# GpSimd's normalisation and SyncE's first residual loads, moved to other places of the attention phase

## The chip, the core and the metric

The kernel runs on one core of one Trainium2 chip. The metric is the device time of one execution in microseconds; the median of three runs is given for the kernel before. The engines have their own instruction queues and run in order: TensorE (PE in the profile, its weight loads PEld), VectorE (DVE), ScalarE (ACT), GpSimd (POOL) and SyncE (SP). They wait for each other by semaphores. Loads and stores are issued by SyncE and ScalarE here.

## The reference

Criss-cross attention over x of 8 x 512 x 96 x 96 (batch, channel, row, column), float32:

```python
q = einsum('bchw,oc->bohw', x, Wq) + bq      # 64 channels
k = einsum('bchw,oc->bohw', x, Wk) + bk
v = einsum('bchw,oc->bohw', x, Wv) + bv      # 512 channels
eH = einsum('bchw,bcpw->bhwp', q, k)         # along the column, own position masked
eW = einsum('bchw,bchp->bhwp', q, k)         # along the row
att = softmax(concatenate([eH, eW], axis=3), axis=3)
attH, attW = att[..., :H], att[..., H:]
out = gamma * (einsum('bcpw,bhwp->bchw', v, attH) + einsum('bchp,bhwp->bchw', v, attW)) + x
```

## The kernel before

Every product is made from float16 halves (high and low parts, three matmuls each). Batches follow one another. While one batch is in attention, the projection (q, k, v) of the next one is interleaved with it, cut into 108 items: 36 blocks of 256 pixels, two items for v and one for q and k in each. A prologue projects the first batch; the last batch has no items beside it.

A batch's attention has three parts. First scores and exponentials of all strips (38 items go beside that part). Then 48 strip groups of four strips, 24 of columns and 24 of rows, are normalised and transposed. Then the products with v: 192 groups in the order of two passes over the channels (tp 0 and 1), in each pass 48 column groups and then 48 row groups; two groups (tt 0 and 1, two channel tiles) share a strip group, and this pair is called a position in the text. So there are a column phase and a row phase in each pass. 30 items lie beside each pass, 3.2 groups an item, and 10 items lie between the passes.

The steps that matter, by engine, each in the order of its own queue:

- **GpSimd** (block at L438). `low_qk` (L466) makes the low half of q and k of a block, once in three items; ScalarE's store of that block (`store_qk`, L571, wait at L572) waits for it. `reduce_xmax` (L461) is an all-reduce over partitions, run once a batch beside item 4 of the first pass, but for the last batch. `normalise(b, j)` (L479, L486) multiplies strip group j by its factor. `add_residual` (L490, L496) adds a chunk of x (tile xr, 128 x 768) to the accumulated output, once VectorE has added the row groups; 24 chunks a pass. In `batch` (L500) the strip groups 0 to 3 are normalised ahead of the first pass, and group i + 4 at position i of the first pass; `add_residual` stands behind it, two groups late.
- **TensorE**. `transpose_group(b, j)` (L1079, matmul L1084) waits for the normalised strip group; at position i of the first pass it takes group i + 2. `attend` (L1087, matmuls L1106 to L1108) makes the product of one group, waits for its v tile (v_in, four buffers) and for one of three output banks, which ScalarE (L662, columns, tt 0) and VectorE (L879, columns, tt 1; L892, rows) empty.
- **SyncE** (block at L321). For each group in order: `load_v` (L363, L368) once in two groups, four tiles ahead, when TensorE has left the buffer; the first three residual loads of a pass (`load_residual`, L379, L382); from group 6 of the row phase on, `store_chunk` (L373, L377), which waits for the residual add of that chunk, and right behind it the residual load three chunks later. There are three xr buffers. A wait in this queue holds all that stands behind it.
- **ScalarE** and **VectorE** evacuate the projections and split them in high and low halves; ScalarE also loads x for the projection (L558) and stores v and q/k.

The order around the change is written out by hand in `batch` of each engine. `groups_after(k, items)` (L311) tells which groups stand behind item k. HALF is 96 groups (a pass), NG is 24, TT is 2, XR is 3, AHEAD is 2.

Of the kernel before, what the change touches and what calls it, by code (L numbers as in the profile page):

```python
# [23 lines left out]
def criss_cross_attention(nc, x, wqkT, wvT, bqk, bv, gamma, out):  # L24
# [20 lines left out]
    NG = L // G  # L45
    NP = NG // 2
    PAIRS = 2 * NP
    TT = 2
    TP = CT // TT
    HALF = 2 * NG * TT  # L50
# [137 lines left out]
    with ExitStack() as ctx:  # L188
# [119 lines left out]
        def scan_at_pair(p):  # L308
            return range(p * SCAN // PAIRS, (p + 1) * SCAN // PAIRS)
# [12 lines left out]
        def _(sp):  # L322
# [16 lines left out]
            def load_next(batch, scan, c):  # L339

                sp.wait_ge(x_next_seen[c % NXT], scan * (SCAN // NXT) + c // NXT + 1)
                for w in range(0, SCW, SCW // 2):
                    sp.dma_start(
                        x_next[c % NXT][:, w:w + SCW // 2], x_scan[batch, :, c * SCW + w:c * SCW + w + SCW // 2]
                    ).then_inc(x_next_loaded[c % NXT], 16)
# [40 lines left out]
            def batch(b, items):  # L386
                load_qk(b)
                if items:
                    for c in range(NXT):
                        load_next((b + 2) % B, b + 1, c)  # L390
                for t in range(V_OUT):
                    wait_alone(sp, v_stored[t], (b + 1) * (ROUNDS["v"] * 16) + 16)
                wait_alone(sp, o_mm, b * GROUPS + ONE0)
                for n in range(VU):
                    load_v(b, n)
                for p in range(PAIRS):
                    if items:
                        for c in scan_at_pair(p):
                            if c + NXT < SCAN:
                                load_next((b + 2) % B, b + 1, c + NXT)  # L400
                for g in range(GROUPS):
                    tp, o, h, tt = group_at(g)
                    if tt and g // TT + VU < LOADS:
                        load_v(b, g // TT + VU)
                    if g % HALF == HALF // 2 - 1:
                        for n in range(XR):
                            load_residual(b, g // HALF * (TT * NCH) + n)
                    if g % HALF >= STORE_LAG:
                        tp, o, h, tt = group_at(g - STORE_LAG)
                        if o == ROW and h % 2:  # L410
                            store_chunk(b, g - STORE_LAG)
                            n = chunk_number(g - STORE_LAG) + XR
                            if n < (g // HALF + 1) * (TT * NCH):
                                load_residual(b, n)
                    if g % HALF == HALF - 1:
                        for last in range(g - STORE_LAG + 1, g + 1):
                            if group_at(last)[2] % 2:
                                store_chunk(b, last)
                                n = chunk_number(last) + XR
                                if n < (g // HALF + 1) * (TT * NCH):  # L420
                                    load_residual(b, n)
# [16 lines left out]
        @block.gpsimd  # L438
        def _(pool):
            pool.sem_inc(qk_ready, QK_READY0)  # L440
            pool.sem_inc(res_added, XR)
            nc.gpsimd.memset(ident[:, :], 0.0).then_inc(ident_zero, 1)
            nc.gpsimd.memset(diag_bf[:, :, :], 0.0).then_inc(ident_zero, 1)
            pool.wait_ge(ident_zero, 2)
            nc.gpsimd.affine_select(
                out=ident[:, :], in_=ident[:, :], compare_op=ALU.not_equal, fill=1.0, base=0,
                pattern=[[-1, L]], channel_multiplier=1,
            ).then_inc(consts_set, 1)
            nc.gpsimd.affine_select(
                out=diag_bf[:, :, :], in_=diag_bf[:, :, :], compare_op=ALU.not_equal, fill=MASKED, base=0,  # L450
                pattern=[[0, G], [-1, L]], channel_multiplier=1,
            ).then_inc(consts_set, 1)
            pool.wait_ge(consts_set, 2)
            nc.gpsimd.tensor_copy(ident_bf[:, :], ident[:, :]).then_inc(consts_set, 1)

            pool.wait_ge(consts_set, 3)
            pool.wait_ge(wmax_own_ready, 1)
            nc.gpsimd.partition_all_reduce(wmax[:, :], wmax_own[:, :], P, RMAX).then_inc(wmax_ready, 1)
            pool.wait_ge(wmax_ready, 1)

            def reduce_xmax(scan):  # L461
                wait_alone(pool, xmax_own_ready, scan + 1)
                nc.gpsimd.partition_all_reduce(xmax[:, :], xmax_own[:, :], P, RMAX).then_inc(xmax_ready, 1)
                wait_alone(pool, xmax_ready, scan + 1)

            def low_qk(m, n):  # L466
                pool.wait_ge(qk_hi_ready, m * NB + n + 1)
                nc.gpsimd.tensor_tensor(  # L468
                    qk_pair[n % 2][:, 1, :], qk_f32[:, :], qk_pair[n % 2][:, 0, :], ALU.subtract
                ).then_inc(qk_ready, 1)  # L470

            def item(m, i):
                n, sub = divmod(i, SUBS)
                if sub == 0 and n > 0:
                    low_qk(m, n - 1)
                if sub == PT and n == NB - 1:
                    low_qk(m, n)

            def normalise(b, j):  # L479
                o, h = strips_at(j)  # L480
                if j == 0:
                    wait_alone(pool, factors_ready, b + 1)
                if j == NG:
                    wait_alone(pool, factor_row_ready, b + 1)
                strips = prob[o][:, h * G:(h + 1) * G, :]
                nc.gpsimd.tensor_tensor(  # L486
                    strips, strips, factor[o][:, h * G:(h + 1) * G].unsqueeze(2).to_broadcast([L, G, L]), ALU.mult,
                ).then_inc(e_grp_ready, 1)

            def add_residual(b, g):  # L490
                tp, o, h, tt = group_at(g)
                px = slice(h // 2 * CH, (h // 2 + 1) * CH)
                pool.wait_ge(row_added, b * (GROUPS // 2) + row_number(g) + 1 + ONE0)
                n = chunk_number(g)
                pool.wait_ge(xr_loaded[n % XR], b * (CHUNKS // XR * 16) + (n // XR) * 16 + 16)
                nc.gpsimd.tensor_tensor(acc[tt][:, px], acc[tt][:, px], xr[n % XR][:, :], ALU.add).then_inc(  # L496
                    res_added, 1
                )

            def batch(b, items):  # L500
                LA = AHEAD + 2
                for k in range(HEAD):
                    if items:
                        item(b + 1, k)
                for p in range(NP):
                    if items:
                        item(b + 1, HEAD + p)
                for k in range(STATS):
                    if items:
                        item(b + 1, HEAD + NP + k)  # L510
                    if k == 4:
                        for j in range(2):
                            normalise(b, j)
                for j in range(2, LA):
                    normalise(b, j)
                for k in range(T_ITEMS if items else GROUPS):
                    if items:
                        item(b + 1, S_ITEMS + k)
                        if k == 4:
                            reduce_xmax(b + 2)  # L520
                    for g in groups_after(k, items):
                        tp, o, h, tt = group_at(g)
                        if tp == 0 and tt == 0 and g // TT + LA < 2 * NG:
                            normalise(b, g // TT + LA)
                        if g % HALF >= RES_LAG:
                            tp, o, h, tt = group_at(g - RES_LAG)
                            if o == ROW and h % 2:
                                add_residual(b, g - RES_LAG)
                        if g % HALF == HALF - 1:
                            for last in range(g - RES_LAG + 1, g + 1):  # L530
                                add_residual(b, last)

            reduce_xmax(0)
            for i in range(ITEMS):
                item(0, i)
                if i == PROLOGUE_SCAN + 2:
                    reduce_xmax(1)
            with pool.Fori(0, B - 1) as b:
                batch(b, True)
            batch(B - 1, False)  # L540
# [629 lines left out]
```

## Time and profile before

| | |
|---|---|
| median of three runs | 4430.83 us (4410.83 to 4435.36) |
| the profiled execution | 4432.19 us, of it the span of the profile 4430.4 us |
| TensorE matmuls busy | 3546.2 us (80%), mean granted clock 0.859 |
| VectorE, ScalarE, GpSimd busy | 2561.2, 1878.5, 1221.3 us (58%, 42%, 28%) |
| DMA | 1179.38 MB, mean 266 GB/s over the span |
| GpSimd normalise (L486) | 384 instructions, 159.0 us (columns) and 154.9 us (rows) |
| GpSimd residual add (L496) | 384 instructions, 714.5 us, 815.9 us idle ahead of them |

The page is of one execution. Busy time is summed over the span; an engine that is idle costs nothing unless another one waits for it. A wait is put down to what ended it. The granted clock is TensorE's, as a share of full speed. The DMA share is the mean busy share of the 16 DMA engines and can exceed 1 a little, since a packet's time counts from its start to its end.

### The profile page before, as it was taken

The numbers are of one execution on the slowest core, as the hardware profiler recorded it, in microseconds if no ns is written. First come the engines' busy times: TensorE is split into PE (matmuls) and PEld (weight loads), VectorE is DVE, ScalarE is ACT, GpSimd is POOL, SyncE is SP. The second block draws the span as 40 slices with busy tenths as digits, with TensorE's granted clock in tenths as the row PEclk, the third lists the DMA queues.
The fourth block names the chain that finished last, engine by engine and source line by source line (L and its number), as shares of the span: only waits on it lengthen the run. The fifth ranks groups of instructions, "written<-read, shape, count | busy, mean of one in ns | idle before, by whom it ended". The sixth has DMA issues, their size and how long they took to land.

```text
span 4430.4 us, 97049 instructions
## 1 busy us (share of the span) xinstructions
PE 3546.2 (80%) x33624; PEld 2449.1 (55%) x33624; DVE 2561.2 (58%) x3802; ACT 1878.5 (42%) x3852; POOL 1221.3 (28%) x1075
## 2 busy tenths in 40 slices
PE   3987888778887887878878788877888788884865
PEld 1544665446654564645655466554665446653765
DVE  6546665466553864548655476555665466653743
ACT  2535634166342752427533374325644156341611
POOL 0010151402513034220343214331152402513253
PEclk9998799888998798987999879989799887997666
DMA  7958598986999769996899968899598996999399
GB/s 282 295 186 270 179 291 265 315 286 183 324 266 329 258 198 304 294 316 217 234 298 297 309 209 254 275 319 297 180 286 266 326 287 181 311 268 301 94 293 303
DMA packets 824053, 1179.38 MB, mean 266 GB/s; under 512 B 56560, under 2 KB 574192, under 8 KB 823536
## 3 DMA queue, kind: packets, MB, share of 16 engines
q1 hardware_dynamic: 509136, 831.94, 61.4%
q10 hardware_dynamic: 314400, 340.86, 24.1%
q8 instruction: 287, 4.70, 0.5%
q14 instruction: 230, 1.88, 0.1%
HBM read 832.83 MB, written 339.74 MB: 265 GB/s over the span
## 4 chain that ended last, share of the span: by engine, by line
issue 36%; DMA 25%; PE 22%; POOL 8%; DVE 3%; SPq 2%; ACT 2%; ACTq 1%; POOLq 0%; DVEq 0%
DMA xr<-x 21%; PE banks L1032 4%; PE banks L1033 4%; PE banks L1034 4%; POOL acc L496 4%; DMA v_in<-v_pixel_major 3%; PE banks L1106 3%; PE banks L1108 2%; PE banks L1107 2%; POOL prob_col L486 2%; POOL qk_pair L468 2%; PE banks L1084 1%; SPq L377 1%; DVE x_lo L803 1%; ACT v_out L590 1%
## 5 line engine op out<-in xcount | busy, mean ns | idle before, releaser
L1032 PE MATMUL banks<-wv_hi,x_hi 128*128 128x512 f16 x2304 | 930.1, 404 | 235.9 <-DVE x_lo L803 235.8
L811 DVE SCALAR_TENSOR_TENSOR v_out<-banks,proj,v_out 128x512 f16<-128x512 f32 x576 | 431.3, 749 | 1031.6 <-ACT v_out L590 1031.3
L496 POOL TENSOR_TENSOR acc<-acc,xr 128x768 f32<-128x768 f32 x384 | 714.5, 1864 | 815.9 <-DMA xr<-x 741.9
L1033 PE MATMUL banks<-wv_lo,x_hi 128*128 128x512 f16 x2304 | 924.2, 401 | 0.0
L1034 PE MATMUL banks<-wv_hi,x_lo 128*128 128x512 f16 x2304 | 919.8, 399 | 0.0
L468 POOL TENSOR_TENSOR qk_pair<-qk_f,qk_pair 128x256 f16<-128x256 f32 x288 | 196.3, 681 | 2125.8 <-ACT qk_pair L606 2117.8
L590 ACT ACTIVATE v_out<-banks,proj 128x512 f16<-128x512 f32 x576 | 391.2, 684 | 888.4 <-PE banks L1034 882.4
L1106 PE MATMUL banks<-prob_row,v_in 96*128 96x96 f16 x3072 | 490.2, 221 | 199.1 <-DMA v_in<-v_pixel_major 185.3
L892 DVE SCALAR_TENSOR_TENSOR acc<-banks,att,acc 128x384 f32<-128x384 f32 x768 | 443.9, 609 | 195.4 <-PE banks L1108 194.4
L1032 PEld LDWEIGHTS banks<-wv_hi,x_hi 128*128 128x128 f16 x2304 | 236.5, 103 | 505.7 <-issue 299.6
L1108 PE MATMUL banks<-prob_row,v_in 96*128 96x96 f16 x3072 | 489.5, 221 | 0.0
L1107 PE MATMUL banks<-prob_row,v_in 96*128 96x96 f16 x3072 | 489.4, 221 | 0.0
L1106 PE MATMUL banks<-prob_col,v_in 96*128 96x96 f16 x3072 | 439.2, 210 | 40.3 <-ACT acc L662 20.9
L1106 PEld LDWEIGHTS banks<-prob_row,v_in 96*128 96x128 f16 x3072 | 326.9, 106 | 236.9 <-issue 144.0
L1072 PE MATMUL banks<-k_hi,q_both 128*96 128x96 f16 x1536 | 356.1, 289 | 120.7 <-ACT prob_row L645 71.7
L1108 PE MATMUL banks<-prob_col,v_in 96*128 96x96 f16 x3072 | 438.0, 209 | 0.0
L1107 PE MATMUL banks<-prob_col,v_in 96*128 96x96 f16 x3072 | 438.0, 209 | 0.0
L662 ACT ACTIVATE acc<-banks,gbv_col,att 128x384 f32<-128x384 f32 x384 | 384.7, 1023 | 119.3 <-PE banks L1108 97.7
L581 ACT ACTIVATE x_hi<-x_raw,proj 128x1024 f16<-128x1024 f32 x289 | 331.4, 1147 | 227.8 <-DMA x_raw<-x 97.3
L803 DVE SCALAR_TENSOR_TENSOR x_lo<-x_raw,proj,x_hi 128x1024 f16<-128x1024 f32 x289 | 398.7, 1380 | 35.9 <-ACT x_hi L581 35.9
L1034 PEld LDWEIGHTS banks<-wv_hi,x_lo 128*128 128x128 f16 x2304 | 236.0, 102 | 307.8 <-issue 62.1
L879 DVE TENSOR_SCALAR acc<-banks,att,gbv_col 128x384 f32<-128x384 f32 x384 | 358.5, 946 | 70.8 <-PE banks L1108 45.7
(104 smaller groups left out, 7029.4 us busy)
## 6 DMA issues: line engine op xcount, KB each, us to landing
v_in<-v_pixel_major SPq DMA_DIRECT2D x768, 384.0 KB, 7.3
x_raw<-x ACTq DMA_DIRECT2D x290, 512.0 KB, 7.2
x_next<-x SPq DMA_DIRECT2D x384, 384.0 KB, 3.7
v_pixel_major<-v_out ACTq DMA_DIRECT2D x576, 256.0 KB, 4.0
xr<-x SPq DMA_DIRECT2D x384, 384.0 KB, 9.5
out<-acc SPq DMA_DIRECT2D x384, 384.0 KB, 8.4
qk_halves<-qk_pair ACTq DMA_DIRECT2D x288, 128.0 KB, 4.1
x_first<-x SPq DMA_DIRECT2D x24, 768.0 KB, 8.2
```

Of the source, the lines that this page charges most:

```text
L496: nc.gpsimd.tensor_tensor(acc[tt][:, px], acc[tt][:, px], xr[n % XR][:, :], ALU.add).then_inc(res_added, 1)
L590: nc.scalar.activation(v_out[k][:, :, 0, :], bank[tile % 2][:, :].rearrange("p (t c) -> p t c", t=CT), ACT.Copy, scale=proj[:, EVAC_V:EVAC ...
L662: nc.scalar.activation(acc_strips[tt][COL][:, h * G:(h + 1) * G, :], out_bank[g % OUTS], ACT.Identity, scale=att[:, O_FACTOR:O_FACTOR + 1] ...
L803: nc.vector.scalar_tensor_tensor(out=x_lo[n % 2][:, :, :], in0=x_raw[n % 2][:, :, :], scalar=proj[:, SCALE_X:SCALE_X + 1], in1=x_hi[n % 2] ...
L811: nc.vector.scalar_tensor_tensor(out=v_out[tile % V_OUT][:, :, 1, :], in0=bank[tile % 2][:, :].rearrange("p (t c) -> p t c", t=CT), scalar ...
L892: nc.vector.scalar_tensor_tensor(out=a, in0=out_bank[g % OUTS], scalar=att[:, O_FACTOR:O_FACTOR + 1], in1=a, op0=ALU.mult, op1=ALU.add,).t ...
L1032: nc.tensor.matmul(dst, s_hi, m_hi, start=(t == 0), stop=False)
L1033: nc.tensor.matmul(dst, s_hi, m_lo, start=False, stop=False)
L1034: last = nc.tensor.matmul(dst, s_lo, m_hi, start=False, stop=(t == CT - 1))
L1106: nc.tensor.matmul(dst[:, g, :], v_hi, p_hi, start=True, stop=False)
L1107: nc.tensor.matmul(dst[:, g, :], v_hi, p_lo, start=False, stop=False)
L1108: last = nc.tensor.matmul(dst[:, g, :], v_lo, p_hi, start=False, stop=True)
```

## The change

GpSimd normalises two strip groups at each position of the first pass, groups 4 + 2i and 5 + 2i at position i, so that positions 0 to 21 take all that is left; these lie in the column phase. Before, the groups 28 to 47 were normalised at positions 24 to 43, in the row phase. SyncE issues the first three residual loads of each pass at group 24 of the pass, in the middle of the column phase; before, at group 47, the last one of it. Nothing is added or removed, and no semaphore changes.

```diff
--- before.py
+++ after.py
@@ -402,7 +402,7 @@
                     tp, o, h, tt = group_at(g)
                     if tt and g // TT + VU < LOADS:
                         load_v(b, g // TT + VU)
-                    if g % HALF == HALF // 2 - 1:
+                    if g % HALF == HALF // 4:
                         for n in range(XR):
                             load_residual(b, g // HALF * (TT * NCH) + n)
                     if g % HALF >= STORE_LAG:
@@ -520,8 +520,9 @@
                             reduce_xmax(b + 2)
                     for g in groups_after(k, items):
                         tp, o, h, tt = group_at(g)
-                        if tp == 0 and tt == 0 and g // TT + LA < 2 * NG:
-                            normalise(b, g // TT + LA)
+                        if tp == 0 and tt == 0:
+                            for j in range(LA + 2 * (g // TT), min(LA + 2 * (g // TT) + 2, 2 * NG)):
+                                normalise(b, j)
                         if g % HALF >= RES_LAG:
                             tp, o, h, tt = group_at(g - RES_LAG)
                             if o == ROW and h % 2:
```

## Rows read from the trace of the kernel before

**Rows 1.** The page: the span, and the chain that ended last, by line.

```profile
span 4430.4 us, 97049 instructions
...
DMA xr<-x 21%; PE banks L1032 4%; PE banks L1033 4%; PE banks L1034 4%; POOL acc L496 4%; DMA v_in<-v_pixel_major 3%; PE banks L1106 3%; PE banks L1108 2%; PE banks L1107 2%; POOL prob_col L486 2%; POOL qk_pair L468 2%; PE banks L1084 1%; SPq L377 1%; DVE x_lo L803 1%; ACT v_out L590 1%
```

**Rows 2.** Busy time by stretch (first, second, last batch): length, engines, clock, DMA share, GB/s.

```profile
503.60:579.90 76.30, 67.16 (x831) 51.18 (x829) 48.68 (x79) 45.99 (x68) 22.61 (x30) 0.93 0.69 194
...
712.70:768.40 55.70, 54.17 (x719) 39.86 (x716) 35.84 (x44) 34.41 (x42) 2.69 (x4) 1.00 0.92 257
...
579.90:693.90 114.00, 87.71 (x912) 62.27 (x909) 60.11 (x95) 26.77 (x46) 62.65 (x48) 0.89 1.00 311
768.40:871.90 103.50, 73.78 (x770) 47.92 (x769) 45.82 (x71) 15.78 (x23) 48.36 (x30) 0.84 1.04 322
1119.10:1226.60 107.50, 86.38 (x912) 61.91 (x909) 57.78 (x95) 26.76 (x46) 63.62 (x48) 0.90 1.00 331
1300.40:1397.80 97.40, 70.17 (x771) 46.54 (x770) 45.95 (x71) 14.42 (x21) 49.04 (x30) 0.88 1.04 344
...
4171.20:4211.10 39.90, 36.61 (x668) 34.01 (x666) 33.28 (x48) 32.58 (x48) 19.51 (x25) 0.95 0.91 221
```

**Rows 3.** Waits: engine and line, waited for; us in total, times, longest.

```profile
POOL acc L496 <- DMA xr<-x: 741.9, 289, 46.9
...
PE banks L1084 <- POOL prob_row L486: 134.0, 53, 5.1
...
PE banks L1084 <- POOL prob_col L486: 59.5, 9, 8.9
...
SPq L377 <- POOL acc L496: 621.3, 283, 5.2
```

**Rows 4.** GpSimd's timeline in the first column phase: start, length, [idle before, its end].

```profile
506.93 3.18 POOL L486 TENSOR_TENSOR prob_col<-prob_col,factor 96x384 f32<-96x384 f32 x4
518.22 0.67 POOL L468 TENSOR_TENSOR qk_pair<-qk_f,qk_pair 128x256 f16<-128x256 f32 x1 [8.11 <-ACT qk_pair L606]
525.24 0.38 POOL L463 PARTITION_ALL_REDUCE xmax<-xmax_own  x1 [6.36 <-issue]
532.80 3.96 POOL L486 TENSOR_TENSOR prob_col<-prob_col,factor 96x384 f32<-96x384 f32 x5 [7.18 <-issue]
543.19 0.67 POOL L468 TENSOR_TENSOR qk_pair<-qk_f,qk_pair 128x256 f16<-128x256 f32 x1 [6.43 <-ACT qk_pair L606]
```

**Rows 5.** Busy time by stretch, TensorE's gap there and what follows.

```profile
525.30:533.70 8.40, 0.05 (x2) 0.03 (x1) 0.75 (x1) 0.69 (x1) 1.22 (x3) 0.77 0.22 74
533.70:541.30 7.60, 7.60 (x77) 6.92 (x78) 2.86 (x5) 3.00 (x4) 3.06 (x4) 0.58 0.41 125
```

**Rows 6.** ScalarE's timeline: the store of the block of that low_qk.

```profile
550.46 0.39 ACTq L574 DMA_DIRECT2D qk_halves<-qk_pair  x1
```

**Rows 7.** GpSimd's timeline: fourth and eighteenth add of the first batch's row phases.

```profile
602.26 1.81 POOL L496 TENSOR_TENSOR acc<-acc,xr 128x768 f32<-128x768 f32 x1 [5.82 <-DMA xr<-x]
...
664.59 1.80 POOL L496 TENSOR_TENSOR acc<-acc,xr 128x768 f32<-128x768 f32 x1 [3.82 <-DMA xr<-x]
...
791.27 1.81 POOL L496 TENSOR_TENSOR acc<-acc,xr 128x768 f32<-128x768 f32 x1 [9.10 <-DMA xr<-x]
...
853.43 1.81 POOL L496 TENSOR_TENSOR acc<-acc,xr 128x768 f32<-128x768 f32 x1 [1.97 <-DMA xr<-x]
```

**Rows 8.** SyncE's timeline at the start of the first row phase.

```profile
580.14 2.48 SPq L382 DMA_DIRECT2D xr<-x  x3
582.87 8.91 SPq L368 DMA_DIRECT2D v_in<-v_pixel_major  x4
```

**Rows 9.** One line's instructions, L486: duration in ns, minimum, median, maximum.

```profile
L486 POOL TENSOR_TENSOR prob_col<-prob_col,factor x192: 817/824/1806, 497.5 to 4184.4; 96x384 f32<-96x384 f32 x192
```

**Rows 10.** The tile v_in, first column phase (from 516 us), then the second.

```profile
DMA to landing us min/median/max: 3.4/4.5/7.5
...
DMA to landing us min/median/max: 3.7/4.8/8.4
```

## The prediction, made before the kernel was run

> **What bounds the kernel now.** The chain that ended last comes first: its largest single entry is the landing of the residual tiles, DMA xr<-x [rows 1]. That sends the reader to the residual's own stretches. One execution is seven batches that carry the projection items of the next batch, and one that does not; each batch has two column phases and two row phases. The table of stretches shows them for the first batch [rows 2]: 76.3 us column, 114.0 us row (to the last residual add), then 55.7 us and 103.5 us. In the second column phase TensorE is busy 54.17 of 55.7 us: it is the bound there. In the row phases the DMA share is 1.00 to 1.04 and the bytes flow at 311 to 344 GB/s: DMA is the bound there, TensorE is busy 88 of 114 us. The first column phase fits neither: TensorE is idle 9 us and DMA stands at 0.69.
>
> The waits tell why [rows 3]. TensorE's transposes (L1084) waited 59.5 us for normalised column strips, nine times, 8.9 us at most, and 134.0 us for row strips, 53 times. GpSimd waited 741.9 us for residual tiles, and SyncE 621.3 us for GpSimd's adds before a store (L377); the next residual load and the next v loads stand behind that wait.
>
> The column wait has one cause. On GpSimd's timeline [rows 4] low_qk ends at 518.89, the all-reduce of the scan starts at 525.24 and the next normalise at 532.80: 13.9 us in which GpSimd normalises nothing. It had passed six positions (a position is two groups, one strip group), so strip groups 0 to 9 were done; TensorE at position 8 wants strip group 10 and stands from 525.3 to 533.7, busy 0.05 us [rows 5]. Behind it, from 533.7 to 541.3, the granted clock is 0.58, TensorE busy throughout.
>
> **Part 1: two normalises a position.** The same 48 instructions a batch of 0.824 us [rows 9]; only their places move. At position i GpSimd does groups 4+2i and 5+2i, so that by the all-reduce it has done groups up to 15 instead of 9. In time: eight normalises from 506.93 on at 0.79 us (3.18 for four, [rows 4]) end at 513.3, ahead of the low_qk at 518.22. Group 16 is wanted at position 14, where TensorE was at about 552 and will be at about 541; GpSimd resumes at 532.80. So the gap goes, in the seven batches that run the all-reduce: 7 x 8.35 = 58.4 us (two of the nine waits are short ones elsewhere). The slow stretch behind it goes too: 7.6 us at 0.58 is 4.4 us of work at full clock (7.6 x 0.58), so 3.1 us each is taken, 21.7 us in all.
>
> What is late next: after 532.80 the ten normalises of positions 6 to 10 (before: five, 3.96 us, [rows 4]) take 7.9 us, and low_qk of that block starts at 540.7. TensorE now runs 8.35 + 3.1 = 11.4 us earlier, so ScalarE comes to the store of that block, which waits for low_qk, at 550.46 - 11.4 = 539.1 [rows 6] and stands until 541.4: 2.3 us, with its evacuations queued behind it. Three output banks hide some of it from TensorE. I take 1.8 us (ends 0 and 3) a batch: -12.6 us. The next low_qk finds GpSimd a few us late as well, but ScalarE's wait for it stands 7.3 us behind (543.19 to 550.46). Part 1: 58.4 + 21.7 - 12.6 = **67.5 us**; ends 58.4 - 21.0 = 37 and 80.
>
> A rule that speaks against putting the normalises there: in the Trainium skill, "SBUF — State Buffer", section "SBUF: two separate sides", GpSimd and VectorE lock one port pair, and the later one stands for the whole of the other's instruction. The trace bears it out once in a while (824 ns at the median, 1806 at most, [rows 9]); every normalise stretched to that maximum is the slower rival below.
>
> **Normalises out of the row phase.** 134.0 us of waits for row strips would seem to go with them. I put this at **0**: the second row phase has no normalise, and its adds come no faster. From the fourth add to the eighteenth it is 602.26 to 664.59 with normalises, 62.3 us, and 791.27 to 853.43 without, 62.2 us [rows 7]. TensorE's wait there becomes one for v_in. Over whole row phases the rates are 311 and 331 GB/s with normalises and 322 and 344 without [rows 2], 3.5% apart; were that all the normalises' doing, a row phase of 110 us would shrink to 106, but much of it lies behind the eighteenth add, where the first row phase has projection items beside its last residual tiles and the second has few. I keep 2.6 us, two thirds, for seven batches as the far end, 18 us. Ends 0 and 18.
>
> **Part 2: three residual loads from the middle of the column phase.** Per row phase 3 x 384 KB = 1.18 MB. Before, they are issued when the last column group is done, and hold the queue ahead of four v loads [rows 8]. If DMA is the bound of the row phase, taking them out of it saves 1.18 MB at 325 GB/s = 3.6 us. SyncE issues them behind the v load of group 23's position and ahead of the next, where it sits waiting for TensorE anyway; their slots have been free since the last adds of the phase before, so that the added waits end at once. Each v load queued behind them lands up to 3.6 us later. It is issued six groups ahead of its use: in the first column phase 6 x (76.3 - 11.4)/48 = 8.1 us against 4.5 us to landing [rows 10], 3.6 us spare: no cost. In the second, 6 x 55.7/48 = 7.0 against 4.8: 2.2 spare, 1.4 us lost. In the last batch, 6 x 39.9/48 = 5.0 [rows 2], nothing spare: what the row phase gains the column phase gives back. So 7 x 3.6 + 7 x (3.6 - 1.4) = **40.6 us**; ends -10 (row phase gains nothing, second column phases lose 7 x 1.4) and 16 x 3.6 = 58.
>
> By the Trainium skill ("DMA: Bandwidth & Descriptors", Specifications) a core's share of HBM ends near 358 GB/s; at that rate the 3.6 us would be 3.3 us and part 2 some 4 us smaller. No stretch here goes over 344 GB/s.
>
> **Sum.** 67.5 + 40.6 = 108.1 us from the profiled execution's 4432.2 us (span 4430.4 and 1.8 around it; the median of the runs is 1.4 us lower): **4324 us**. Its own ends: 4432.2 - 156 = 4276 and 4432.2 - 27 = 4405.
>
> **Rivals.**
> *Latency, not bandwidth.* Three residual buffers go round in landing + add + store; if that trip and not the byte rate sets the pace, the fourth load, gated by TensorE's progress and not by the first three, starts when it did and part 2 gives 0: 4432.2 - 67.5 = 4365. For it: GpSimd's 741.9 us of waits; against it: the DMA share of 1.00 and over. 14%.
> *The row strips count in full.* If TensorE does not fall into the v_in wait, 134 us more goes: 4190. Against it: [rows 7]. 7%.
> *The gap changes its name.* The late low_qk holds ScalarE, hence TensorE, for as long as the normalise did: part 1 gives 0, 4432.2 - 40.6 = 4392. It needs 11 us where I find 2.3. 7%.
> *Slower: GpSimd becomes the bound of the first column phase.* It gets 44 normalises, 13.9 us of all-reduce and five low_qk of 0.67 us there. At 0.824 us that is 53.5 us in a phase of 65; at 1.07 us it fills the phase, and each low_qk then holds the projection. At the maximum seen, 1.806 us, it is 96.7 us, 20.4 us over the present 76.3: 7 x 20.4 = 143 slower, less 40.6: 4534. 4%.
> *It does not do what it says.* Positions 0 to 21 take groups 4 to 47, all before the row phase at position 24, and the load's semaphore allows the early issue; if the schedule still held both back, 4432. 2%.
>
> **How the numbers follow.** Forecast 66%. A measurement of this kernel tells about 0.5% (22 us) from no change. Faster: the forecast, the first two rivals and half of the third (its ends reach 4442), 0.90; same: the other half and the last, 0.06; slower: 0.04. The range 4272 to 4395 takes in the forecast's ends but for its last 10 us, the first rival and the third; it leaves out the second, the fourth, the fifth and some 5% of tails.
>
> **What would show it.** Part 1: TensorE's wait for column strips falls from 59.5 to about 1 us, the first column phase from 76 to 66 us, its granted clock from 0.93 to near 1, with a ScalarE or TensorE gap of about 2 us some 20 us into it. Row strips: waits of L1084 there go, and v_in waits of about the same sum stand in their place. Part 2: the first three xr loads land during the column phase, the first add of a row phase waits for VectorE alone, and both row phases are 3 to 4 us shorter at the same GB/s; the second column phase grows by 1 to 2 us. The prediction is wrong if the row phases keep their length or shrink by 10 us and more, or if a column phase is longer than before.

## The result and the profile after

| | before | after |
|---|---|---|
| median of 20 runs each (one of before took 11172.03 us, the ratio leaves it out) | 4436.82 us | 4414.01 us |
| ratio of after to before | | 0.9956 (0.994 to 0.9972) |
| span of the profiled execution | [rows 1] | 4428.3 us |

The change makes the kernel 0.44% faster, some 20 us, where 4324 us was forecast and 4395 was the upper end. The profiled execution of after lies at the top of its runs (4428.3 of span in 4430.1 us, while the runs go from 4397.5 to 4430.1), so the phases below say where time went, and the medians say how much. In it the first column phases and the row phases of the seven batches are together some 40 us shorter; the second column phases are 21 us longer, the last batch 10 us (256.3 to 266.7 us for its four phases).

The mean of each phase over the seven batches that carry projection items, in us, shows the miss. A column phase goes from ScalarE's first evacuation in it to its last, a row phase from there to the end of the last residual add. "Part 1" and "part 2" are experiments with one part alone.

| phase | before | forecast | after | part 1 | part 2 |
|---|---|---|---|---|---|
| first column | 75.9 | -9.6 | 75.5 | 76.2 | 76.3 |
| first row | 110.2 | -3.6 | 108.8 | 108.8 | 109.3 |
| second column | 55.3 | +1.4 | 58.4 | 55.5 | 58.7 |
| second row | 101.6 | -3.6 | 97.5 | 100.4 | 98.1 |

The chain of after still has the residual tiles first. A VectorE line that had no entry in [rows 1], L770, stands in it now. (Lines of the kernel behind the second hunk are one higher than before: the transposes are L1085, the products L1107, ScalarE's evacuation L663, the split of x L804.)

```profile
DMA xr<-x 23%; POOL acc L496 4%; PE banks L1033 4%; PE banks L1034 4%; PE banks L1035 4%; POOL prob_col L486 4%; PE banks L1107 3%; PE banks L1109 2%; PE banks L1108 2%; DMA v_in<-v_pixel_major 2%; POOL qk_pair L468 2%; SPq L377 1%; DVE floor L770 1%; PE banks L1085 1%; DMA x_first<-x 1%
```

The busy time by stretch of after, the stretches of [rows 2] (first batch, then the first column phase of the last batch):

```profile
504.60:580.60 76.00, 67.16 (x830) 51.12 (x828) 55.29 (x79) 45.44 (x67) 38.64 (x48) 0.93 0.74 209
...
580.60:689.80 109.20, 85.35 (x912) 58.75 (x910) 56.72 (x95) 26.77 (x47) 49.03 (x30) 0.91 1.01 315
...
708.60:765.60 57.00, 54.31 (x717) 39.75 (x715) 35.66 (x44) 34.60 (x42) 2.69 (x4) 1.00 0.96 268
...
765.60:863.30 97.70, 69.52 (x774) 46.63 (x772) 45.17 (x71) 14.50 (x22) 49.70 (x30) 0.88 1.03 330
...
4158.80:4205.20 46.40, 38.35 (x667) 36.66 (x666) 33.08 (x48) 32.89 (x48) 32.84 (x42) 0.85 0.86 218
```

GpSimd has 48 instructions in the first column phase instead of 30, so the normalises moved. The phase is 76.00 us long all the same, TensorE is busy for the same 67.16 us, and the clock stays at 0.93. VectorE is busy 55.29 us with as many instructions as before, 79, instead of 48.68: 6.6 us more for the same work.

The waits of the whole run in after, which answer to [rows 3]:

```profile
POOL acc L496 <- DMA xr<-x: 700.5, 304, 7.2
...
PE banks L1107 <- DMA v_in<-v_pixel_major: 289.2, 164, 5.1
```

```profile
PE banks L1085 <- DVE prob_col L866: 41.1, 13, 6.1
PE banks L1107 <- ACT acc L663: 38.5, 22, 11.6
PE banks L1085 <- POOL prob_col L486: 1.6, 3, 0.6
```

The wait of the transposes for normalised column strips went from 59.5 us to 1.6, as forecast. It has two successors: 41.1 us on VectorE's low halves (L866), 3.5 before, and 38.5 us on ScalarE's evacuation, 20.9 before. The timelines of the first batch show what makes them. GpSimd, after (start, length, what ran, idle before it and what ended that):

```profile
526.01 0.38 POOL L463 PARTITION_ALL_REDUCE xmax<-xmax_own  x1 [6.10 <-issue]
533.54 7.44 POOL L486 TENSOR_TENSOR prob_col<-prob_col,factor 96x384 f32<-96x384 f32 x8 [7.16 <-issue]
540.94 1.61 POOL L486 TENSOR_TENSOR prob_row<-prob_row,factor 96x384 f32<-96x384 f32 x2
542.51 0.67 POOL L468 TENSOR_TENSOR qk_pair<-qk_f,qk_pair 128x256 f16<-128x256 f32 x1
543.14 7.89 POOL L486 TENSOR_TENSOR prob_row<-prob_row,factor 96x384 f32<-96x384 f32 x10
550.99 0.68 POOL L468 TENSOR_TENSOR qk_pair<-qk_f,qk_pair 128x256 f16<-128x256 f32 x1
551.62 7.90 POOL L486 TENSOR_TENSOR prob_row<-prob_row,factor 96x384 f32<-96x384 f32 x10
```

ScalarE, after: the store of that block, and the next evacuation.

```profile
543.34 0.38 ACTq L575 DMA_DIRECT2D qk_halves<-qk_pair  x1
543.84 0.49 ACT L651 ACTIVATE prob_col<-banks 96x384 f16<-96x384 f32 x1 [4.06 <-POOL qk_pair L468]
```

VectorE, after: the scales of the batch after the next (`make_scales`), then the low halves of a column strip.

```profile
551.90 0.15 DVE L769 TENSOR_SCALAR bound<-bound 128x1 f32<-128x1 f32 x1
552.09 7.46 DVE L770 TENSOR_SCALAR floor<-bound 128x3 int32<-128x3 int32 x1
559.58 0.17 DVE L773 TENSOR_SCALAR unscale<-floor 128x3 f32<-128x3 f32 x1
...
560.72 0.55 DVE L866 SCALAR_TENSOR_TENSOR prob_col<-banks,prob_col 96x384 f16<-96x384 f32 x1
```

TensorE, after: its two gaps of this phase.

```profile
545.28 0.22 PE L1107 MATMUL banks<-prob_col,v_in 96*128 96x96 f16 x1 [2.20 <-ACT acc L663]
...
561.42 0.84 PE L1085 MATMUL banks<-ident,prob_col 96*96 96x96 f32 x4 [6.13 <-DVE prob_col L866]
```

Read together: GpSimd resumes at 533.54 with a backlog and runs without a break, two low_qk of 0.67 us among it, until 559.52. Its low_qk ends at 543.18, ScalarE's store comes right behind it after 4.06 us of standing, and TensorE stands 2.20 us: a gap of this kind was forecast, of 1.8 us. At 552.09 VectorE starts a bit operation on 128 x 3 integers. It ends at 559.55, 0.03 us after the row of ten normalises, and takes 7.46 us. The low halves of the next column strip are queued behind it, and TensorE stands 6.13 us for them. In the seven batches this operation takes 7.46, 7.43, 7.46, 4.40, 5.80, 7.45 and 7.44 us, and each time it ends within 0.03 us of the end of GpSimd's row. Behind the new gap the granted clock is as low as it was behind the old one (0.58, [rows 5]), with TensorE busy throughout (after, busy time by stretch):

```profile
561.40:569.00 7.60, 7.58 (x72) 6.55 (x73) 6.23 (x10) 2.60 (x4) 0.00 (x0) 0.57 0.46 139
```

### The profile page after: what moved, and what is told of

Its sections match the earlier page's. It is cut to its first block, busy times and chain, and to the rows that moved or that the text cites. A ratio compares the mean times of both kernels' runs of the same rounds, so it can differ in the third digit from the quotient of the medians.

```text
span 4428.3 us, 97049 instructions
## 1 busy us (share of the span) xinstructions
PE 3545.5 (80%) x33624; PEld 2431.6 (55%) x33624; DVE 2586.0 (58%) x3802; ACT 1875.7 (42%) x3852; POOL 1246.6 (28%) x1075
## 4 chain that ended last, share of the span: by engine, by line
issue 33%; DMA 26%; PE 21%; POOL 10%; DVE 4%; SPq 3%; ACT 2%; ACTq 1%; POOLq 0%; DVEq 0%
DMA xr<-x 23%; POOL acc L496 4%; PE banks L1033 4%; PE banks L1034 4%; PE banks L1035 4%; POOL prob_col L486 4%; PE banks L1107 3%; PE banks L1109 2%; PE banks L1108 2%; DMA v_in<-v_pixel_major 2%; POOL qk_pair L468 2%; SPq L377 1%; DVE floor L770 1%; PE banks L1085 1%; DMA x_first<-x 1%
## 5 line engine op out<-in xcount | busy, mean ns | idle before, releaser
L1107 PE MATMUL banks<-prob_row,v_in 96*128 96x96 f16 x3072 | 475.0, 217 | 309.9 <-DMA v_in<-v_pixel_major 259.9
L1107 PEld LDWEIGHTS banks<-prob_row,v_in 96*128 96x128 f16 x3072 | 318.8, 104 | 367.0 <-issue 229.6
L1107 PE MATMUL banks<-prob_col,v_in 96*128 96x96 f16 x3072 | 449.0, 212 | 79.9 <-ACT acc L663 38.5
L1109 PE MATMUL banks<-prob_row,v_in 96*128 96x96 f16 x3072 | 475.5, 217 | 0.0
L1108 PE MATMUL banks<-prob_row,v_in 96*128 96x96 f16 x3072 | 475.0, 217 | 0.0
L663 ACT ACTIVATE acc<-banks,gbv_col,att 128x384 f32<-128x384 f32 x384 | 385.8, 1022 | 158.1 <-PE banks L1109 126.8
L1108 PE MATMUL banks<-prob_col,v_in 96*128 96x96 f16 x3072 | 448.0, 211 | 0.0
L1109 PE MATMUL banks<-prob_col,v_in 96*128 96x96 f16 x3072 | 448.0, 211 | 0.0
L804 DVE SCALAR_TENSOR_TENSOR x_lo<-x_raw,proj,x_hi 128x1024 f16<-128x1024 f32 x289 | 387.1, 1339 | 37.1 <-ACT x_hi L582 37.1
```

Of the source, the lines that this page charges most:

```text
L663: nc.scalar.activation(acc_strips[tt][COL][:, h * G:(h + 1) * G, :], out_bank[g % OUTS], ACT.Identity, scale=att[:, O_FACTOR:O_FACTOR + 1] ...
L804: nc.vector.scalar_tensor_tensor(out=x_lo[n % 2][:, :, :], in0=x_raw[n % 2][:, :, :], scalar=proj[:, SCALE_X:SCALE_X + 1], in1=x_hi[n % 2] ...
L1107: nc.tensor.matmul(dst[:, g, :], v_hi, p_hi, start=True, stop=False)
L1108: nc.tensor.matmul(dst[:, g, :], v_hi, p_lo, start=False, stop=False)
L1109: last = nc.tensor.matmul(dst[:, g, :], v_lo, p_hi, start=False, stop=True)
```

## The experiments

Times are medians beside runs of the kernel before on the same chip, which were 4433.36 us for the first four, 4429.47 for the next four and 4443.44 (one run) for the last. First the two parts alone.

**Part 1 alone.**

```diff
-                        if tp == 0 and tt == 0 and g // TT + LA < 2 * NG:
-                            normalise(b, g // TT + LA)
+                        if tp == 0 and tt == 0:
+                            for j in range(LA + 2 * (g // TT), min(LA + 2 * (g // TT) + 2, 2 * NG)):
+                                normalise(b, j)
```

> GpSimd's part of the change alone (two normalises a position), SyncE's loads as before. Two theories of why the first column phase kept its 76 us. Port theory: VectorE's small bit operation of the scale computation (L770 with the change, 7.4 us; 0.8 us before) stands until GpSimd's unbroken row of normalises ends, and ScalarE's wait for the late low_qk adds 2.2 us; both come from the two normalises a position. Then the column phase stays at 75 to 77 us with gaps of 2.2 and about 6.1 us, the bit operation takes 4 to 7.5 us in the seven batches with items, the second column phase is back at 55 to 56 us, and the time is 4415 to 4445, within 0.5% of before. Rival (the early residual loads disturb the first column phase): its length falls to about 66 us and the time to 4360 to 4380.

Measured: 4419.56 us, ratio 0.997 (0.9954 to 0.9987). The line of the bit operation in this kernel (duration in ns: minimum, median, maximum):

```profile
L770 DVE TENSOR_SCALAR floor<-bound x9: 169/5204/6874, 64.8 to 3756.1; 128x3 int32<-128x3 int32 x9
```

The first column phase stays at 76.2 us, so the new gap is made by the normalises and needs no early load. Where the 14 us between the medians come from is not shown: the profiled execution took 4434.53 us, no less than that of before, and while its row phases are 1.4 and 1.2 us a batch shorter, its other phases take as much more.

**Part 2 alone.**

```diff
-                    if g % HALF == HALF // 2 - 1:
+                    if g % HALF == HALF // 4:
```

> SyncE's part of the change alone, normalises as before. Port theory: the first column phase keeps TensorE's gap of 8.2 to 8.9 us and its 76 us, the bit operation takes 0.8 us; second column phases 57 to 60 us instead of 55.5, second row phases (last column group to last add) 97 to 98 us instead of 101.6, first row phases 1 to 4 us shorter; the last batch loses some us in its column phases. Time 4405 to 4430, that is 0.1 to 0.6% faster. If the loads were worth what was forecast (40 us) it would be 4392.

Measured: 4428.83 us, ratio 0.9989 (0.9972 to 1.0006): no difference that can be told. The bit operation is as in before (169/770/812 ns). The busy time by stretch of this kernel, second column phase and second row phase of the first batch:

```profile
706.70:765.90 59.20, 55.85 (x717) 40.69 (x714) 35.55 (x44) 34.47 (x42) 2.69 (x4) 0.97 0.92 256
765.90:862.30 96.40, 70.33 (x771) 47.06 (x769) 44.82 (x71) 14.48 (x22) 49.89 (x30) 0.88 1.03 336
```

The second row phase does get shorter, 101.6 to 98.1 us in the mean of seven batches. The second column phase gives it back, 55.3 to 58.7. The last batch, all four phases together, goes from 256.3 to 262.5.

**The bit operation late.** In the changed kernel the scales are made behind item 22 of the products instead of item 10, when GpSimd has no normalise left.

```diff
-                        if k == 10:
+                        if k == 22:
                             make_scales(b + 2)
```

> The whole change, with VectorE's scale computation moved from item 10 of the pass to item 22, that is from the middle of GpSimd's row of normalises into the row phase, where GpSimd's instructions stand apart. Port theory: the bit operation takes 2 us at most, TensorE's gap of 6.1 us goes with some 2.5 to 3 us of lowered clock behind it, the gap of 2.2 us stays, the first column phase is 66 to 69 us: 7 x 8.5 = 60 us under the changed kernel, 4345 to 4365, 1.4 to 1.9% under before. Rival (the late low_qk and ScalarE's wait make that gap): the column phase stays at 76 us and the time at 4400 to 4425.

Measured: 4393.27 us, ratio 0.9915 (0.9895 to 0.9934): about half of what was expected of it. The bit operation and the split of x (L804) in this kernel:

```profile
L770 DVE TENSOR_SCALAR floor<-bound x9: 169/169/170, 63.7 to 3769.6; 128x3 int32<-128x3 int32 x9
...
L804 DVE SCALAR_TENSOR_TENSOR x_lo<-x_raw,proj,x_hi x289: 1250/1275/7451, 66.8 to 4007.7; 128x1024 f16<-128x1024 f32 x145
```

Its timelines in the second batch, GpSimd and then VectorE:

```profile
1073.53 7.88 POOL L486 TENSOR_TENSOR prob_row<-prob_row,factor 96x384 f32<-96x384 f32 x10
```

```profile
1075.05 7.44 DVE L804 SCALAR_TENSOR_TENSOR x_lo<-x_raw,proj,x_hi 128x1024 f16<-128x1024 f32 x1
```

The bit operation is free at 0.17 us, and the next VectorE instruction that meets the row stands in its place: the split, usually 1.27 us, takes 7.44 and ends at 1082.49, its own 1.08 us behind the row. In the seven batches this split takes 3.39 to 7.45 us. So the cause is not that operation but the row of normalises. The first column phase is 72.6 us in the mean.

**The same delay in the kernel before.**

```diff
-                        if k == 10:
+                        if k == 22:
                             make_scales(b + 2)
```

> The kernel before with nothing but the scale computation moved from item 10 to item 22. Port theory: it cost 0.8 us there and hid behind nothing that matters, so 4420 to 4450, within 0.3% of before, with the 8.35 us gap unchanged. If the move by itself is worth something, over 0.5% faster.

Measured: 4427.36 us, ratio 0.9992 (0.9974 to 1.001). Where there is no long row, the place of the scales is worth nothing that can be told. The profiled execution, 4413.02 us, also shows how far row phases differ by themselves: they are 0.9 and 1.0 us a batch shorter than in before, with no normalise and no load moved.

**The all-reduce out of the first column phase**, in the kernel before, in the change, and in part 1 alone. GpSimd's backlog is the all-reduce's doing; it goes to the second column phase, where GpSimd is busy for 2.69 of 55.7 us [rows 2], and the scales with it.

```diff
-                        if k == 4:
+                        if k == 44:
                             reduce_xmax(b + 2)
...
-                        if k == 10:
+                        if k == 50:
                             make_scales(b + 2)
```

In the kernel before:

> The kernel before with the all-reduce of the scan moved from item 4 to item 44 and the scale computation from item 10 to item 50, both into the second column phase, where GpSimd has nothing but low_qk. One normalise a position, loads as before. It measures what the column gap is worth by itself, with no long row of normalises. If the working of the prediction for the gap holds (8.35 us and 3.1 us of lowered clock a batch): first column phase 65 us, second one unchanged at 55 to 57, time 4345 to 4365, ratio to before 0.980 to 0.985. If what is gained there is given back in the row phases, first column phase 65 us but time over 4400.

Measured: 4362.14 us, ratio 0.9851 (0.9828 to 0.9874). In the change:

> The whole change with the same two steps moved to items 44 and 50. Port theory: GpSimd is never behind by more than one block, the rows of normalises without a break are ten long at most, so that VectorE's instructions with two SBUF inputs stand 0 to 6 us in them and not 7.4 us in each batch; gap of the all-reduce and ScalarE's 2.2 us gap both gone; first column phase 65 to 69 us; time 4325 to 4365. If rows of ten are as bad as the long one: first column phase over 72 us and time over 4375.

Measured: 4346.5 us, ratio 0.9812 (0.9793 to 0.9832). In part 1 alone:

> Two normalises a position, all-reduce and scale computation at items 44 and 50, residual loads as before: e6 without the early loads. Early loads worth their forecast: 30 to 40 us slower than e6. Worth what the traces of the parts show (some 1 to 3 us a batch, less 10 us in the last): e8 within 15 us of e6. Against e5 it shows what the normalises' leaving the row phase is worth: 0 by the prediction, up to 18 us by its far end.

Measured: 4342.71 us, ratio 0.9809 (0.9788 to 0.983), the lowest median of all. The first column phase of the first batch, by stretch, with the all-reduce late in the kernel before:

```profile
505.60:569.70 64.10, 63.59 (x831) 48.78 (x829) 46.30 (x67) 45.51 (x68) 22.16 (x29) 1.00 0.85 230
```

in the change:

```profile
504.30:569.80 65.50, 63.75 (x831) 48.75 (x829) 46.54 (x67) 45.68 (x68) 41.13 (x47) 1.00 0.90 243
```

and in part 1 alone:

```profile
504.40:568.40 64.00, 63.49 (x829) 48.69 (x827) 46.70 (x67) 45.67 (x67) 40.99 (x47) 1.00 0.84 230
```

TensorE is busy 63.59 of 64.10 us at full clock with 29 GpSimd instructions, and as well with 47. So 44 normalises fit in this phase, once nothing has held them up. The means of seven batches with the all-reduce late:

| phase | before | change | part 1 |
|---|---|---|---|
| first column | 64.0 | 65.4 | 64.0 |
| first row | 109.7 | 106.5 | 106.1 |
| second column | 56.4 | 58.8 | 56.35 |
| second row | 100.5 | 98.3 | 101.2 |

Three sizes follow. The column gap with its slow clock is worth 75.9 - 64.0 = 11.9 us a batch, 83 us in its phase and 67 us in the whole run; 7 us of the difference are the second column phases, 1.0 us longer with the all-reduce in them, and the other 9 lie in no phase that stands out. Normalises out of the row phase are worth 4362.14 - 4342.71 = 19.4 us. The early loads are worth nothing that can be told: 4346.5 us with them and 4342.71 without, and the runs of the two overlap (4344.23 to 4348.3, and 4337.34 to 4350.39).

**The tiles of the strips in each other's place.** In the change, the allocation of the two strip tiles is swapped: does the address decide when VectorE stands?

```diff
-    prob_row, prob_row_at = place("prob_row", [L, L, L], F32)
     prob_col, prob_col_at = place("prob_col", [L, L, L], F32)
+    prob_row, prob_row_at = place("prob_row", [L, L, L], F32)
```

> The change with the two probability tiles' places in SBUF swapped and nothing else. In the changed kernel VectorE's split of x got in between the normalises of column strips within 0.6 us, but its bit operation (and with the scale computation late, the split too) stood to the end of the row of normalises when these were of row strips. If the address decides: with the places swapped the bit operation takes under 1.5 us and the split of x stands for several us near the start of the column phase. If the order of the work decides (row strips come last, behind the backlog): the bit operation still takes 4 to 7.5 us and the split at the start 1.9 us at most. The time is that of the changed kernel within 1% either way.

Measured, one run: 4405.94 us. The bit operation takes 169/5778/7457 ns and stands in all seven batches, 5.08 to 7.46 us, each time to the end of GpSimd's row, as in after; the split near the start of the phase takes 1.86 us at 500.01 and 1.25 us at 511.89. The address does not decide.

**The scales early.** In the change, behind item 7 instead of 10, so that the bit operation meets the start of the unbroken row.

```diff
-                        if k == 10:
+                        if k == 7:
                             make_scales(b + 2)
```

> The change with the scale computation at item 7 instead of item 10, so that VectorE's bit operation comes some 2 us after GpSimd has resumed from the all-reduce, with more than twenty normalises still to run without a break, instead of some 18 us after it. If a waiting VectorE instruction stands whenever GpSimd's row goes on without a break: the bit operation takes 15 us or more, or the whole rest of the row. If it stands only late in a long row (as the split of x, which got in 4 us after the all-reduce in the changed kernel): under 1 us, the split of x then stands for 2 to 7 us in the third stretch of the row as with the scale computation at item 22, first column phase 71 to 74 us, time within 0.7% of that kernel's ratio of 0.9915.

Measured, one run: 4380.96 us. The bit operation and the split in this kernel:

```profile
L770 DVE TENSOR_SCALAR floor<-bound x9: 169/483/849, 64.4 to 3690.7; 128x3 int32<-128x3 int32 x9
...
L804 DVE SCALAR_TENSOR_TENSOR x_lo<-x_raw,proj,x_hi x289: 1248/1274/7471, 67.4 to 3998.5; 128x1024 f16<-128x1024 f32 x145
```

The split in the first batch and in the second, from VectorE's timeline, and these two column phases by stretch:

```profile
556.91 7.47 DVE L804 SCALAR_TENSOR_TENSOR x_lo<-x_raw,proj,x_hi 128x1024 f16<-128x1024 f32 x1
...
1085.16 1.26 DVE L804 SCALAR_TENSOR_TENSOR x_lo<-x_raw,proj,x_hi 128x1024 f16<-128x1024 f32 x1
```

```profile
508.20:581.60 73.40, 66.99 (x829) 50.55 (x826) 55.21 (x79) 45.25 (x67) 38.70 (x48) 0.95 0.76 216
...
1036.70:1103.10 66.40, 64.27 (x829) 48.63 (x826) 49.27 (x79) 45.15 (x67) 39.81 (x48) 1.00 0.85 239
```

GpSimd's row is as in after: 30 normalises without a break, with two low_qk among them. With 26 to 28 of them still to come, the bit operation gets in after 0.7 us at most. The split, some 20 us into the row, stands to its end in four batches of seven (6.2 us three times, 4.6 once) and not in the other three. The phase is 73.4 to 74.1 us in the four and 66.4 to 66.9 in the three: one such stand costs about 7 us.

## Why the prediction was wrong, step by step

**The gap goes: right, and its size too.** The wait for normalised column strips fell from 59.5 to 1.6 us. Freed of its successors, by the all-reduce's other place, the first column phase is 64 us; the working had 76.3 - 11.4 = 65, and the 80 us of gap and clock together measure 83 in the phase, 67 in the whole run. The clock stands at 1.00 there.

**"What is late next": the step that failed.** The term of 12.6 us given back counts ScalarE alone: 2.3 us of standing and 1.8 us of TensorE a batch, with 3 as the far end. Measured in the seven batches: 4.06 to 5.63 us and 2.20 to 3.79. For VectorE the sum has no term, as the prediction did not ask which of its instructions would meet ten normalises in a row. VectorE stood 4.4 to 7.46 us there in all seven batches, TensorE behind it 3.07 to 6.13, and the clock went down behind the new gap (0.57) as it had behind the old. In the first batch that is 2.20 + 6.13 = 8.3 us of gaps where there were 8.4. So the rival whose gap changes its name came about, by another road: it was tied to ScalarE alone, found to need 11 us from it, and given 7%; ScalarE gave 2.2 us and VectorE the rest.

**The lock rule was turned one way only.** The prediction asked by how much VectorE stretches GpSimd (1806 ns at most) and not how long GpSimd holds VectorE. Stretched normalises did come, 21 of 384 in after against 7 in before, 2.10 us at most, each beside a split of x; they did not decide. The kernel before already showed the second, on the same operation; its line:

```profile
L769 DVE TENSOR_SCALAR floor<-bound x9: 169/811/824, 63.9 to 3762.0; 128x3 int32<-128x3 int32 x9
```

0.81 us at the median against 0.17 at the least: in the seven batches it ends 0.03 us behind the normalise that it met. In the change:

```profile
L770 DVE TENSOR_SCALAR floor<-bound x9: 168/7433/7457, 65.9 to 3740.0; 128x3 int32<-128x3 int32 x9
```

By the Trainium skill ("SBUF — State Buffer", section "SBUF: two separate sides") the one that starts second blocks until the other's instruction has finished. That VectorE stands while GpSimd works agrees with these lines; that it would stand for one instruction does not: 7.46 us takes in nine normalises from their start to their end, and the measurement decides.

**Normalises out of the row phase, put at 0: too low.** 19.4 us measured between the medians with the all-reduce late, just past the far end of 18. Of TensorE's waits between the same two kernels 137.1 us for row strips went, and those for v_in rose from 191.1 to 263.6 us, by about half of that sum and not by all of it. The rows it rested on hold: from the fourth add to the eighteenth, the mean of seven batches is 59.6 us with normalises and 59.3 without (all-reduce late in both). The gain lies behind the eighteenth add, 27.8 to 25.3 us to the end of the last. The same stretch takes 27.8 to 28.8 us in all four kernels that normalise there and 25.3 to 26.5 in all seven that do not. The prediction had put that difference down to projection items; they are the same in both kernels.

**Part 2, 40.6 us: wrong in what is given back.** With part 2 alone, the row phase of the second pass gains 3.5 us where 3.6 were forecast; in the six kernels with early loads it takes 97.3 to 99.0 us, in the five without 100.4 to 101.6. The column phase pays 3.3 us where 1.4 was put: in the first batch TensorE's busy time grows from 54.17 to 55.85 us, at a clock of 0.97 instead of 1.00, and it idles 59.20 - 55.85 = 3.35 us instead of 1.53. In the first pass the row phase gains 0.9 us, not 3.6, and no more than it differs by itself (109.3 us too with the scales alone moved): the first add starts 3.6 us sooner, 4.8 instead of 8.4 us behind the last column group, and from the first add to the fourth it takes 15.4 us instead of 13.4. SyncE issues the fourth load when it did (after, SyncE's timeline):

```profile
592.70 1.51 SPq L377 DMA_DIRECT2D out<-acc  x1
594.40 0.59 SPq L382 DMA_DIRECT2D xr<-x  x1
```

In before this load was issued at 592.54. In the mean of seven batches it comes 12.7 us behind the last column group in before and 13.3 in after. The last batch, which was put at nothing won or lost, loses 6.1 us with part 2 alone. Together: 7 x (0.4 - 0.9 + 3.3 - 3.5) + 6.1 = 1 us, nothing won. The rival "latency, not bandwidth" had the right sum, 0, by luck: in the second pass too the fourth load is issued no sooner (part 2 alone, 11.6 us behind the last column group against 11.7), and that row phase is shorter all the same.

**The sum.** -67.5 became about -14 (part 1 alone, by the medians), -40.6 became nothing that can be told, and the two together some -20 by the ratio. The range missed because its ends took in a wait on ScalarE of up to 3 us and no wait on VectorE. The slower rival, GpSimd as the bound of the phase, had no part: 44 normalises fit.

## What to carry to other kernels

When work of one engine is pressed together to close a gap, list what every other engine will meet in that stretch, VectorE's short ones beside GpSimd above all: a tiny instruction that stands there holds all that is queued behind it. Look at the spread of short instructions in the profile of before (here 169 ns at the least, 811 at the median): a minimum far below the median can be a stall, here one that the denser schedule made nine times as long. And take the cause away rather than the symptom: moving the all-reduce and the scales, two constants, gave 67 us, while normalising ahead of it moved the gap to another engine.

## What the hardware did that was not expected

VectorE stood behind GpSimd for far longer than one instruction. The bit operation took up to 7.46 us instead of 0.17, and the split of x up to 7.47 instead of 1.27, both to the end of GpSimd's unbroken row, whose last stretch is ten normalises of 0.79 us each. What goes with it is how far GpSimd had come in that row, 32 instructions with its two low_qk. In the changed kernel, part 1 alone, the bit operation late, the tiles swapped and the scales early, such a VectorE instruction met the row behind its 22nd instruction 35 times, and 32 times it stood to the end; the other three are splits with the scales early. Of those that met one of the first eleven none stood over 0.7 us. It is not the tile's address (swapped, the same), and not that the strips are those of rows: with the all-reduce late, stretches of ten of them, each with GpSimd idle ahead of it, let the split in after 0.04 us at most. Why the place in the row matters stays open. Other instructions in the same stretch did not stand: the one-column float operation at 551.90 took 0.15 us.

The price of the all-reduce was not in its 0.38 us. GpSimd showed no work for 6.10 us ahead of it and 7.16 us behind it, 13.6 us in all, each time with no wait that the profile shows. At the head of either idle time two MODIFY_POOL_CONFIG instructions stand in the trace of after, 8 to 18 ns each (520.10 and 520.13 us, then 526.62 and 526.65). The Trainium skill ("GPSIMD Engine Reference", section "Instruction dispatch") puts the first call to freshly loaded code at about 6 us with no visible instruction. The 5.9 us from the first pair to the all-reduce and the 6.9 us from the second to the next normalise agree with that in size; no run here shows that loading is what fills them.
